# Preparation of an attention and expert layer without loops: ScalarE normalises, one PSUM bank each for q, k and v, first group fetched and its row maxima begun inside

## The diff under test

Preparation is written out for all 8 chunks, without loops. ScalarE normalises, as `x * rstd + shift` with `shift = -mean * rstd` made by GpSimd (two more small operations a chunk); VectorE no longer does. q, k and v have one PSUM bank each and the transposed rows two, so that the three banks of the maxima exist from the start. The fills of `q_diag` go from VectorE to GpSimd. SyncE writes the zero rows early, and issues the fetches of groups 0 and 1 among the stores of the chunks, instead of behind the barrier. 23 of the 34 units of group 0 run on TensorE and VectorE inside `prepare`: 3 in step 6, 8 in step 7 and 12 in step 8, each step's behind that step's projection. In `attention` the remaining 11 units come first, then the transposition of the maxima, then the 18 units of group 1 (before, three of these came ahead of the transposition). The 8 transfers of group 0's maxima are issued half by SyncE and half by ScalarE, and GpSimd splits these maxima before it spreads v and adds the output bias to x.

```diff
+LEAD_AT = {6: range(0, 3), 7: range(3, 11), 8: range(11, 23)}
+LEAD = 23
...
         @block.sync
-            with sp.Fori(0, B) as b:
-                for s in range(2):
...
-                    sp.dma_start(kd[:, DH:2 * DH, :], kl[s][:].bitcast(F32)).then_inc(stored[s], 16)
+            def store_parts(c):
+                b, s = divmod(c, 2)
+                cols = slice(HALF * s, HALF * s + HALF)
+                for flat, first, part, done in ((q_parts, DH, qh, qh_done), (k_parts, 0, kh, kh_done), (q_parts, 0, ql, ql_done), (k_parts, DH, kl, kl_done)):
+                    sp.wait_ge(done, c + 1)
+                    sp.dma_start(flat[b:b + 1, :, first:first + DH, cols].rearrange("b h r c -> (b h) r c"), part[s][:].bitcast(F32)).then_inc(stored[s], 16)
...
+            sp.wait_ge(zero_fill, 1)
+            sp.dma_start(q_parts.rearrange("b h r c -> (b h) r c")[:, 2 * DH:2 * DH + 2, :], zeros[:]).then_inc(rows_out, 16)
+            store_parts(0)
+            store_parts(1)
+            sp.wait_ge(rows_out, 16)
             for s in range(2):
+                sp.wait_ge(stored[s], STORED)
+            sp.wait_ge(slot_fill, 2)
+            fetch_queries(sp, mx, keep, q_parts, 0)
+            store_parts(2)
+            fetch_keys(sp, mx, keep, k_parts, 0)
+            store_parts(3)
+            store_parts(4)
+            sp.wait_ge(slot_fill, 4)
+            fetch_queries(sp, mx, keep, q_parts, 1)
+            store_parts(5)
+            fetch_keys(sp, mx, keep, k_parts, 1)
+            store_parts(6)
+            store_parts(7)
             for s in range(2):
-                sp.wait_ge(stored[s], STORED * (B + 1))
+                sp.wait_ge(stored[s], STORED * B)
...
         @block.gpsimd
...
+                nc.gpsimd.tensor_scalar(neg_mean[:, t], mean_var[:, t, 0], -1.0, 0.0, ALU.mult, ALU.add).then_inc(eps_done, 1)
...
+                nc.gpsimd.tensor_tensor(shift[:, t], neg_mean[:, t], rstd[:, t], ALU.mult).then_inc(rstd_done, 1)
...
         @block.vector
-                    ins = nc.vector.tensor_scalar(xn[s][:, t, :], x_all[:, n, :], mean_var[:, n, 0:1], rstd[:, n:n + 1], ALU.subtract, ALU.mult)
...
+            for c in range(2 * B + 1):
+                if c < 2 * B:
+                    low_part(c)
+                if c + 2 < 2 * B:
+                    statistics(c + 2)
...
+                if c > 0:
+                    keep_values(c - 1)
...
+                for s in LEAD_AT.get(c, ()):
+                    take_unit(nc, dve, mx, keep, 0, s)
...
         @block.scalar
+                    ins = nc.scalar.activation(xn[s][:, t, :], x_all[:, n, :], ACT.Identity, bias=shift[:, n:n + 1], scale=rstd[:, n:n + 1])
...
+            for c in range(2 * B + 1):
+                if c < 2 * B:
+                    high_part(c)
+                if c + 1 < 2 * B:
+                    normalise(c + 1)
+                if c > 0:
+                    q_and_k(c - 1)
...
         @block.tensor
+            for c in range(2 * B + 1):
+                if c < 2 * B:
+                    transpose_rows(c)
...
+                if c > 0:
+                    project(c - 1)
+                if c == min(LEAD_AT):
+                    pe.wait_ge(mx.qk_in[0], QK_IN)
+                for s in LEAD_AT.get(c, ()):
+                    if s > 2:
+                        pe.wait_ge(mx.buffer_read, s - 2)
+                    fill_unit(nc, pe, mx, keep, 0, s)
...
 # attention, TensorE
-            for s in range(NUNIT):
+            for s in range(LEAD, NUNIT):
                 max_unit(0, s)
+            turn_max(0)
             for s in range(EARLY):
                 max_unit(1, s)
-                if s == TURN_AFTER:
-                    turn_max(0)
...
 # attention, SyncE (ScalarE: put_max(act, 0, (2, 3)))
-            load_queries(sp, 0)
-            load_queries(sp, 1)
-            load_keys(sp, 1)
-            put_max(0)
+            put_max(sp, 0, (0, 1))
```

More of the change, by code:

```diff
@@ L125, in ring_order @@
     keys = [("max", 0, s) for s in range(NUNIT)]
-    for s in range(EARLY):
-        keys.append(("max", 1, s))
-        if s == TURN_AFTER:
-            keys.append(("turn", 0))
+    keys.append(("turn", 0))
+    keys += [("max", 1, s) for s in range(EARLY)]
     for n in range(NG):
@@ L187, in layer_kernel, with __init__ @@
             )
-            prepare(nc, keep, x_tiles, Wq, bq, Wk, bk, Wv, bv, Wo, bo, Wg, q_parts, k_parts)
-            attention(nc, keep, rt, q_parts, k_parts, heads_out, inverse, Ws1, Ws3, Ws2)
+            mx = Maxima(nc, attn)
+            prepare(nc, keep, mx, x_tiles, Wq, bq, Wk, bk, Wv, bv, Wo, bo, Wg, q_parts, k_parts)
+            attention(nc, keep, rt, mx, q_parts, k_parts, heads_out, inverse, Ws1, Ws3, Ws2)
         feed_forward(nc, keep, rt, out_tiles, We1, We3, We2)
+class Maxima:
+    def __init__(self, nc, ctx):
+        self.ps = ctx.enter_context(nc.psum_tensor("ps_max", [P, 3, 512], F32))
+        self.row_max = [ctx.enter_context(nc.sbuf_tensor(f"row_max{i}", [P, 2 * NBLOCK], F32)) for i in range(2)]
+        self.masked = [ctx.enter_context(nc.sbuf_tensor(f"masked{i}", [P, HALF], BF16)) for i in range(2)]
+        self.qk_in = [ctx.enter_context(nc.semaphore(f"qk_in{i}")) for i in range(3)]
+        self.unit_done, self.buffer_read = (ctx.enter_context(nc.semaphore(n)) for n in ("unit_done", "buffer_read"))
@@ new lines, with fetch_queries @@
+QK_IN = 16 * 4 * GH
+def fetch_queries(eng, mx, keep, q_parts, n):
+    slot, q_flat = n % 3, q_parts.rearrange("b h r c -> (b h) r c")
+    for h in range(GH):
+        r = ROWS * h
+        rows = q_flat[n * GH + h].rearrange("r (i c) -> r i c", c=QB)
+        eng.dma_start(keep["q_diag"][slot][r + DH:r + PARTS + 2, :, h % 2, :].bitcast(F32), rows).then_inc(mx.qk_in[slot], 16)
+        eng.dma_start(keep["q_diag"][slot][r:r + DH, :, h % 2, :].bitcast(F32), rows[DH:2 * DH, :, :]).then_inc(mx.qk_in[slot], 16)
@@ new lines, in fetch_keys, with fill_unit @@
+def fetch_keys(eng, mx, keep, k_parts, n):
+    slot, k_flat = n % 3, k_parts.rearrange("b h r c -> (b h) r c")
+    for h in range(GH):
+        r, rows = ROWS * h, k_flat[n * GH + h]
+        eng.dma_start(keep["k_rows"][slot][r + DH:r + PARTS, :].bitcast(F32), rows).then_inc(mx.qk_in[slot], 16)
+        eng.dma_start(keep["k_rows"][slot][r:r + DH, :].bitcast(F32), rows[0:DH, :]).then_inc(mx.qk_in[slot], 16)
+def fill_unit(nc, pe, mx, keep, m, s):
+    slot, bank, at = m % 3, bank_of("max", m, s), 0
+    pair, parts = MAX_UNITS[s]
+    rows = slice(QB * pair, QB * pair + QB)
+    for i, key, n, _ in parts:
+        ins = nc.tensor.matmul(mx.ps[:, bank, at:at + n], keep["q_diag"][slot][rows, i, :, :].rearrange("p h r -> p (h r)"),
+                               keep["k_rows"][slot][rows, key:key + n], start=True, stop=True)
+        at += n
+    ins.then_inc(mx.unit_done, 1)
@@ new lines, in take_unit @@
+def take_unit(nc, dve, mx, keep, m, s):
+    pair, parts = MAX_UNITS[s]
+    use, bank, at = reads_until("max", m, s), bank_of("max", m, s), 0
+    dve.wait_ge(mx.unit_done, NUNIT * m + s + 1)
+    if use > 2 and parts[0][3]:
+        dve.wait_ge(mx.buffer_read, use - 2)
+    for i, _, n, masking in parts:
+        best = mx.row_max[m % 2][:, NBLOCK * pair + i:NBLOCK * pair + i + 1]
+        src = mx.ps[:, bank, at:at + n]
+        if masking:
+            start = best if i >= TALL else 2.0 * MASKED
+            ins = nc.vector.tensor_tensor_reduce(mx.masked[use % 2][:, at:at + n], src, keep["mask_bf"][:, HALF - n:HALF],
+                                                 1.0, start, ALU.add, ALU.max, best)
+        else:
+            ins = nc.vector.reduce_max(best, src, AX)
+        at += n
+    ins.then_inc(mx.buffer_read, 1)
@@ L481, in prepare @@
         ql, kl = pair("ql", [P, HALF], F32R), pair("kl", [P, HALF], F32R)
[L482 to L493, removed]
+        ps = ctx.enter_context(nc.psum_tensor("ps_prep", [P, 5, 512], F32))
+        ps_q, ps_k, ps_v = (ps[:, 2 + i, :] for i in range(3))
+        w_psum = ps_v.rearrange("p (n d) -> p n d", n=4)
+        x_in, w_in, b_in = sem("x_in"), sem("w_in"), sem("b_in")
+        consts, ident_ready, mask_ready, neg_half_ready = sem("consts"), sem("ident_ready"), sem("mask_ready"), sem("neg_half_ready")
+        wT_done, w_hi_done, w_ready = sem("wT_done"), sem("w_hi_done"), sem("w_ready")
+        zero_fill, slot_fill, one_fill, rows_out = sem("zero_fill"), sem("slot_fill"), sem("one_fill"), sem("rows_out")
+        stats_step, mv_done, eps_done, root_done, rstd_done = (sem(n) for n in ("stats_step", "mv_done", "eps_done", "pow_done", "rstd_done"))
+        xn_done, xT_done, xh_done, xl_done = sem("xn_done"), sem("xT_done"), sem("xh_done"), sem("xl_done")
+        q_done, k_done, v_done, v_out = sem("q_done"), sem("k_done"), sem("v_done"), sem("v_out")
+        qf_done, kf_done, qh_done, kh_done = sem("qf_done"), sem("kf_done"), sem("qh_done"), sem("kh_done")
+        ql_done, kl_done = sem("ql_done"), sem("kl_done")
```

(179 more changed lines are left out.)

182 lines of the change are left out of this document (59 added, 123 removed).

## The program it belongs to

```python
def _L0_attn_ref(x, Wq, bq, Wk, bk, Wv, bv, Wo, bo):
    q = x @ Wq.T + bq
    k = x @ Wk.T + bk
    v = x @ Wv.T + bv
    q, k, v = (split(q), split(k), split(v))
    scores = jnp.einsum('bhqd,bhkd->bhqk', q, k) / jnp.sqrt(jnp.float32(HEAD_DIM))
    scores = jnp.where(mask, scores, jnp.float32(NEG))
    attn = jax.nn.softmax(scores, axis=-1)
    out = jnp.einsum('bhqk,bhkd->bhqd', attn, v)
    out = out.transpose(0, 2, 1, 3).reshape(batch, seq, D_MODEL)
    return out @ Wo.T + bo
...
x = x + _L0_attn_ref(_layernorm(x), ...)
x = x + _L0_ffn_ref(_layernorm(x), ...)
return x
```

## Where the time went without the edit

| | before |
|---|---|
| time, median of 3 | 827.18 us (825.62 to 834.8) |
| the profiled execution: its time | 827.84 us |
| its span | 826.1 us |
| mean granted TensorE clock | 0.877 |
| busy PE, DVE, ACT, POOL | 83%, 71%, 54%, 39% of the span |

### Its profile

One profiled execution on the slowest core, in us unless ns is written; L12 is line 12 of the kernel. 1 busy time (PEld: TensorE's weight loads), 2 busy tenths in 40 slices (PEclk: granted clock), 3 DMA queues, 4 the chain that ended last, 5 costly groups with the idle time before them and its releaser, 6 DMA issues. The chain is left out here.

```text
span 826.1 us, 14898 instructions
## 1 busy us (share of the span) xinstructions
PE 688.5 (83%) x4352; PEld 407.2 (49%) x4352; DVE 582.5 (71%) x1887; ACT 445.4 (54%) x976; POOL 321.3 (39%) x434
## 2 busy tenths in 40 slices
PE   3771999999999999999999999998465798988870
PEld 2670554444444435444435444442454787777660
DVE  5870997999888968888878888843461765555545
ACT  2451026877776666776666776687221335454440
POOL 5656011333123351366341365326236015555550
PEclk9675559999999988999988999999587799999995
DMA  4555110221113101124101224012251112222219
GB/s 121 152 159 168 34 41 26 49 48 42 22 41 102 33 19 48 50 57 124 39 18 48 57 56 117 12 34 61 80 176 48 38 35 75 82 69 72 71 50 305
DMA packets 82941, 59.52 MB, mean 72 GB/s; under 512 B 40256, under 2 KB 69696, under 8 KB 82864
## 3 DMA queue, kind: packets, MB, share of 16 engines
q1 hardware_dynamic: 78208, 48.76, 21.7%
q0 software_dynamic: 4320, 8.92, 3.2%
q10 hardware_dynamic: 336, 0.92, 0.4%
HBM read 32.45 MB, written 23.48 MB: 68 GB/s over the span
## 5 line engine op out<-in xcount | busy, mean ns | idle before, releaser
L991 ACT ACTIVATE probs<-ps_scores 128x512 f32<-128x512 f32 (+2 forms) x640 | 311.3, 560 | 168.4 <-PE ps_scores L1123 155.9
L1145 PE MATMUL ps_max<-k_rows,q_diag 64*128 64x512 f32 (+7 forms) x768 | 242.8, 416 | 29.6 <-DMA q_diag<-q_parts 17.6
L1123 PE MATMUL ps_scores<-q_diag,k_rows 64*128 64x512 f32 (+2 forms) x640 | 209.4, 433 | 3.5 <-ACT probs L991 3.3
L1045 DVE TENSOR_REDUCE row_max<-ps_max 128x1 f32<-128x512 f32 x256 | 166.7, 684 | 45.5 <-PE ps_max L1145 42.7
L1145 PEld LDWEIGHTS ps_max<-k_rows,q_diag 64*128 64x128 f32 x768 | 125.4, 205 | 96.9 <-DVE row_max L1042 42.8
L1183 PE MATMUL ps_out<-probs,v_one 128*32 128x512 f32 (+3 forms) x1536 | 169.2, 529 | 0.8 <-POOL probs L892 0.7
L1123 PEld LDWEIGHTS ps_scores<-q_diag,k_rows 64*128 64x128 f32 x640 | 102.0, 195 | 128.3 <-ACT probs L991 101.5
L892 POOL TENSOR_SCALAR_AFFINE_SELECT probs<-probs 128x512 f32<-128x512 f32 x128 | 81.4, 636 | 214.6 <-ACT probs L991 214.3
L1042 DVE CUSTOM_DVE_ANT_0 masked<-ps_max,mask_bf 128x64 bf16<-128x64 f32 (+7 forms) x256 | 114.4, 452 | 26.1 <-PE ps_max L1145 24.4
L1042 DVE CUSTOM_DVE_ANT_0 masked<-ps_max,mask_bf,row_max 128x512 bf16<-128x512 f32 (+7 forms) x256 | 131.3, 513 | 0.0
L1339 POOL DMA_INDIRECT y_tok<-y,rows x71 | 68.0, 958 | 98.2 <-DVE y L1415 82.9
(11 more groups left out here) (201 smaller groups left out, 862.1 us busy)
## 6 DMA issues: line engine op xcount, KB each, us to landing
rows<-x_sorted SPq DMA_DIRECT2D x71, 65.0 KB
q_diag<-q_parts SPq DMA_DIRECT2D x64, 72.0 KB
spare<-y_tok SPq DMA_DIRECT2D x16, 256.0 KB, 5.6
k_rows<-k_parts SPq DMA_DIRECT2D x60, 64.0 KB
heads_out<-heads SPq DMA_DIRECT2D x128, 18.0 KB
x_all<-in_L_attn_x SPq DMA_DIRECT2D x4, 512.0 KB
q_parts<-qh SPq DMA_DIRECT2D x8, 256.0 KB
k_parts<-kh SPq DMA_DIRECT2D x8, 256.0 KB
```

The lines of the kernel that those rows point to most:

```text
L991: nc.scalar.activation(probs[:, c % SLOTS_P, h:h + together, 0:w], ps_scores[:, i % 4, 0:together * w].rearrange("p (h w) -> p h w", h=tog ...
L1045: ins = nc.vector.reduce_max(best, src, AX)
L1123: nc.tensor.matmul(out, k_rows[slot][rows, P * j:P * j + P], moving, start=True, stop=True).then_inc(scores_done, 1)
L1145: ins = nc.tensor.matmul(ps_max[:, bank, at:at + n], q_diag[slot][rows, i, :, :].rearrange("p h r -> p (h r)"), k_rows[slot][rows, key:key ...
```

## Expected

The prediction took a serial lead-in before the first scores as the bound: barrier 3 us earlier, first score some 25 earlier at 90 us, 1 us back for the clock, so 827 - 24 = 803 us, range 794 to 813.

## On the chip

Run time went down by 2.5%.

The changed kernel takes 804.51 us (median of 10 runs, 799.78 to 811.13) against 828.44 us before (10 runs, 817.66 to 835.47). The ratio is 0.9752, 95% interval 0.9703 to 0.9802: 16 to 25 us less. The ratio counts executions in the chip's fast state alone, so it is not the quotient of the two medians (0.971). The profiled execution took 805.94 us, its span 804.2 us, mean granted clock 0.888 (826.1 us and 0.877 before).

The account below looks back on a forecast made before the run.

Parts of the forecast that it names:

- Behind the barrier: Barrier to first scores: 8.5 us wait and 23 units (15.2 us) removed, first score 20.2 us behind instead of 42.9.
- 1 us at the transposition: Behind the barrier: 1 us added because TensorE and VectorE meet at the transposition with no unit between.
- Where the barrier comes: End of preparation: barrier put at 70 us, 3 earlier, and called less sure.
- the 6 us estimated: Preparation: chunks of 5.5 us instead of about 6.3, 6 us gained over eight chunks.
- the 3 us taken off for it: Preparation: gain partly lost to query fetches, waits for stores and 12 units behind the last projection; barrier only 3 earlier.
- the 12.8 us of query fetches: SyncE's queue in preparation: 16 query fetches of 0.80 us between stores, counted in full only in the slower case.
- It stays on the path to the end: After the first scores: nothing is changed, so what they gain should reach the end almost whole.
- The 1 us taken back for the clock: Whole kernel: 1 us of the gain given back because the clock has less time to rise.
- 25 us at the first scores: First scores: expected at 90 us, some 25 earlier.
- The way to be slower: Preparation: fetches, ScalarE's store waits and 23 units all add; barrier past 95, total 835 us; slower by over 1% 0.02.
- VectorE's four normalisations of 0.93 us: Preparation: VectorE loses four normalisations of 0.93 us a chunk, which bounded a chunk of about 6.3 us.

## Looking back

### Why the prediction was right, and where it was wrong

**What made the kernel faster.** The first scores come 20.0 us earlier (95.5 us instead of 115.5) and everything behind them is as long as before (461.0 us from first to last score, 460.8 before). Of the 20.0 us, 13.0 are the 23 units of row maxima that run inside preparation (in a unit TensorE fills a PSUM bank and VectorE reduces it): with all 34 behind the barrier again the first scores came at 108.6 us and the kernel took 815.67 us. 7.5 are the rewritten chunks: with units and fetches behind the barrier again, so that only the rewritten preparation was left, the first scores came at 108.1 us and the kernel took 818.85 us, ratio to before 0.9861 (0.9816 to 0.9906). The fetches moved inside are worth -0.5 by themselves; those of group 0 are what the units inside need. 13.0 + 7.5 - 0.5 is 20.0.

**Behind the barrier: right.** The prediction took away the wait of 8.5 us for the rows and 23 units of 0.66 us, kept 29 units and 1 us at the transposition, and put the first scores 20.2 us behind the barrier. They came 20.1 us behind it. The pace of a unit, measured before the change over 52 units, held, and so did the 1 us: with all 34 units behind the barrier in the new order, first unit to first scores took 35.4 us, 34.4 before.

**Where the barrier comes: wrong by 5.4 us.** This is the term that was mis-sized. The prediction put it at 70 us, 3 earlier than before; it came at 75.4, 2.7 later. Both halves were too small. The chunks gain more than the 6 us estimated: alone, the rewritten preparation passes the barrier 9.8 us earlier (62.9 us). What was put inside costs more than the 3 us taken off for it: 12.5 us, of which 10.3 come with the 32 fetches alone and 2.2 with the units on top. With the fetches alone it is SyncE's issue time: its last store leaves 9.9 us later (68.0 us instead of 58.1), with the queue full from 32.5 us on: 16 fetches of queries held it for 12.5 us and 16 of keys for 6.9. The prediction had seen the 12.8 us of query fetches in the queue and booked them as a rival, and let only a part of them count.

**The overlap was read too simply.** The prediction added and took off costs as if each stood alone. They do not: with four buffers instead of two for the parts of q and k, ScalarE's wait of 4.76 us for the stores went and the barrier stayed at 75.1 us; with group 1's 16 fetches behind the barrier it came at 74.7. With the units inside, the chain from the first unit through two projections and 22 more units, 24 us in order on TensorE and VectorE, ends some 2 us later than the queue of stores lets the barrier come (73.2 us without the units). Part of that chain runs at the lower clock: when its first unit started 3.1 us earlier, with the four buffers, its two projections took 2.3 us longer, at a granted clock of 0.50 to 0.55 instead of 0.62 to 0.79. What would shorten the chain was not tried.

**It stays on the path to the end: right.** The prediction expected what the first scores gain to reach the end almost whole, and it did: 20.0 us at the first scores, 21.9 between the two spans, 20.5 by the ratio (0.0248 x 828.44, interval 16 to 25). The 1 us taken back for the clock was not needed: the granted clock rises from 0.50 some 10 us behind the first scores, as before. That the predicted 803 us lie within 2 us of the median, 804.51, is luck: the sum had 25 us at the first scores, 5 too many, and the two medians happen to differ by 23.9 us, 3.4 more than the ratio says.

**The way to be slower: did not happen.** It had all fetches and units add to preparation and the barrier past 95 us. The units cost the barrier 2.2 of their 15.2 us. They fill time in which VectorE was idle (it is busy 7.5 of the 20 us from 40 to 60 us with units inside, 3.5 without), and the last 12 begin while the stores that the fetches had put back are still being issued.

**VectorE was the right suspect, by half.** The prediction said that VectorE's four normalisations of 0.93 us bounded a chunk. The 0.93 is a mean over instructions that overlap: the busy time in that row, 17.1 us for 24, is 0.71 each, or 2.9 us a chunk instead of 3.7. And little of it is VectorE's own work: with GpSimd idle four normalisations took 1.11 us. With VectorE normalising in the rewritten preparation alone the barrier came at 67.3 us, with ScalarE at 62.9: 4.5 of 9.8 us. The other 5.3 us (no loops, order, banks, fills on GpSimd) were not told apart. In the full change, where the units set the pace, the engine that normalises is worth 2.4 us.

### What to carry to other kernels

Work behind a barrier is worth moving ahead of it where the engines that it needs stand idle there, but price it with what has to move along. Here 15.2 us of units added only 2.2 us, because fetches moved with them had already put the barrier back by 10.3 us; in all, 25.0 us of waiting and units behind the barrier were exchanged for 12.5 us ahead of it. Price a fetch that moves forward by the issue time it takes from the queue it joins as well as by the latency it hides: here 9.8 us of waiting were exchanged for those 10.3 us, and the move paid only because it let the units follow. When several waits end close together, taking one away shows nothing; sum the chain that comes next before booking the gain.

### What the runs showed of the hardware

GpSimd held up VectorE's normalisation. Four passes of 128x128 from SBUF to SBUF took VectorE 1.11 us while GpSimd stood idle, and 5.18 us while GpSimd ran two fills and two subtractions of 0.96 to 1.81 us, one after the other. ScalarE did four such passes in 1.64 us both with GpSimd idle and beside the same fills. Not all of VectorE's work is held up: its low part of the transposed rows, which reads one operand from PSUM, took 0.69 us with GpSimd idle and beside one of its subtractions. The Trainium skill says in "SBUF — State Buffer", section "SBUF: two separate sides", that the port pair which VectorE and GpSimd share is an exclusive lock, held for a whole instruction, against a VectorE operation in a two-port mode (or, where GpSimd reads SBUF, one with two SBUF inputs), and that ScalarE never waits on anyone; the trace agrees, with the numbers just given, though it does not show which mode VectorE was in.

Issue time in SyncE's queue added up: 19.4 us for 32 fetches, 0.7 to 1.0 us for one of the queries. The Trainium skill says in "DMA: Bandwidth & Descriptors", section "Issuing engines are not separate DMA queues", that issuing from several engines saves only the time of initiating, "which is usually small relative to the DMA itself". For one transfer this case does not contradict it: with the fetches behind the barrier the first unit started 3.5 us after the last query fetch of its group had been issued. For 32 in one queue it was not small: they moved the last store by 9.9 us.
